# Delaying the transposes of an output projection by one unit

## The diff under test

Copies to `dsb` are still emitted right after a unit's matmuls, but the transposes, the add and the store of that unit are put on a list and emitted after the next unit's matmuls (`flush_dpend(2)` leaves the two youngest halves on the list; `flush_dpend(0)` empties it at the end). `dsb` and `xdb` get four buffers instead of two, with four load semaphores; `outb` keeps two.

```diff
-        xd_free = {0: 0, 1: 0}
-        dsb_free = {0: None, 1: None}
-        dtr_free = {0: None, 1: None}
+        xd_free = {0: 0, 1: 0, 2: 0, 3: 0}
+        dsb_free = {0: None, 1: None, 2: None, 3: None}
+        dpend = []
+        ob_ctr = [0]
+
+        def flush_dpend(keep):
+            while len(dpend) > keep:
+                sl4, th, v_d, nxd, dt0, oc0 = dpend.pop(0)
+                ob = ob_ctr[0] % 2
+                ob_ctr[0] += 1
+                kb.wait("tensor", "V", v_d)
+                kb.guard(4 + th)
+                fns = []
+                for i4 in range(4):
+                    fns.append(lambda e, o=bank(4 + th)[:, i4 * 128:(i4 + 1) * 128],
+                               i=dsb[sl4][:, i4 * 128:(i4 + 1) * 128]:
+                               e.transpose(o, i, idf[:]))
+                t_tr = t_run(fns)
+                dsb_free[sl4] = ("T", t_tr)
+                kb.wait("vector", "T", t_tr)
+                kb.wait("vector", f"yd{sl4}", nxd)
+                kb.wait("vector", f"yo{ob}", ou_free[ob])
+                v_o = kb.v(lambda e, o=outbf[ob][:], x=xdb[sl4][:], s=bank(4 + th):
+                           e.tensor_tensor(o, s, x, ALU.add))
+                xd_free[sl4] = v_o
+                kb.release(4 + th, "V", v_o)
+                kb.wait("sync", "V", v_o)
...
+                ou_free[ob] = dma("sync", f"yo{ob}", odst, view3(outbf[ob][:], 128))
...
                 for th in range(2):
-                    sl = un % 2
+                    sl4 = un % 4
                     un += 1
-                    kb.wait("sync", "V", xd_free[sl])
-                    nxd = dma("sync", f"yd{sl}", view3(xdb[sl][:], 128),
+                    kb.wait("sync", "V", xd_free[sl4])
+                    nxd = dma("sync", f"yd{sl4}", view3(xdb[sl4][:], 128),
...
                     last_v = v_d
-                    kb.wait("tensor", "V", v_d)
...
-                    t_tr = t_run(fns)
...
-                    ou_free[sl] = dma("sync", f"yo{sl}", odst, view3(outbf[sl][:], 128))
+                    dpend.append((sl4, th, v_d, nxd, dt, oc))
                 mm_free[oc] = ("V", last_v)
+                flush_dpend(2)
             gw_free[ws] = kb.cnt["T"]
 
+        flush_dpend(0)
```

More of the change, by code:

```diff
@@ L140, in build_nc @@
                      "g0", "g1", "gk0", "gk1", "gk2", "gk3", "gw0", "gw1",
-                     "yd0", "yd1", "yo0", "yo1", "gc", "gq",
[1 row of a table added]
                      "yc0", "yc1", "yc2", "yc3", "yc4", "yc5", "yc6", "yc7"]
@@ L273, in build_nc @@
         dsb = [pview(poolf, "dsb0", (128, 512), F32, 0),
-               pview(poolf, "dsb1", (128, 512), F32, 2048)]
+               pview(poolf, "dsb1", (128, 512), F32, 2048),
+               pview(poolf, "dsb2", (128, 512), F32, 12288),
+               pview(poolf, "dsb3", (128, 512), F32, 14336)]
         xdb = [pview(poolf, "xdb0", (128, 512), F32, 4096),
-               pview(poolf, "xdb1", (128, 512), F32, 6144)]
+               pview(poolf, "xdb1", (128, 512), F32, 6144),
+               pview(poolf, "xdb2", (128, 512), F32, 16384),
+               pview(poolf, "xdb3", (128, 512), F32, 18432)]
         outbf = [pview(poolf, "outb0", (128, 512), F32, 8192),
@@ L1230, in build_nc @@
         gw_free = {0: 0, 1: 0}
-        xd_free = {0: 0, 1: 0}
-        dsb_free = {0: None, 1: None}
-        dtr_free = {0: None, 1: None}
+        xd_free = {0: 0, 1: 0, 2: 0, 3: 0}
+        dsb_free = {0: None, 1: None, 2: None, 3: None}
         ou_free = {0: 0, 1: 0}
         mm_free = {0: None, 1: None}
+        dpend = []
[22 more added lines that the diff above has]
+                kb.wait("sync", "V", v_o)
+                odst = OUT[th * 512:(th + 1) * 512,
+                           dt0 * 256 + oc0 * 128: dt0 * 256 + (oc0 + 1) * 128].rearrange(
+                    "(i p) j -> p i j", p=128)
+                ou_free[ob] = dma("sync", f"yo{ob}", odst, view3(outbf[ob][:], 128))
         un = 0
@@ L1280, in build_nc @@
                     kb.wait("vector", "T", tmm)
-                    if dsb_free[sl]:
-                        kb.wait("vector", dsb_free[sl][0], dsb_free[sl][1])
-                    v_d = kb.v(lambda e, d=dsb[sl][:], s=pp[:, th * 512:(th + 1) * 512]:
+                    if dsb_free[sl4]:
+                        kb.wait("vector", dsb_free[sl4][0], dsb_free[sl4][1])
+                    v_d = kb.v(lambda e, d=dsb[sl4][:], s=pp[:, th * 512:(th + 1) * 512]:
                                e.tensor_copy(d, s))
                     last_v = v_d
-                    kb.wait("tensor", "V", v_d)
[L1287 to L1294, removed]
-                    t_tr = t_run(fns)
[L1296 to L1308, removed]
-                    ou_free[sl] = dma("sync", f"yo{sl}", odst, view3(outbf[sl][:], 128))
+                    dpend.append((sl4, th, v_d, nxd, dt, oc))
                 mm_free[oc] = ("V", last_v)
+                flush_dpend(2)
             gw_free[ws] = kb.cnt["T"]
+        flush_dpend(0)
         kb.wait("sync", "yo0", 16 * uses.get("yo0", 0))
```

## What the kernel has to compute

```python
xn = layernorm(x)
c_q = xn @ w_q_down
c_kv = xn @ w_kv_down
scores = (q_nope @ w_uk) @ c_kv.T + rope(q_rope) @ rope(k_rope).T
out_lat = softmax(causal(scores / sqrt(192))) @ c_kv
attn = (out_lat @ w_uv) @ w_out            # 32 heads of 128 -> 4096
h = einsum('nd,krd->nkr', xn, A)           # 64 experts of rank 16
ffn = einsum('nkr,kdr->nd', h * G, B) * 2  # G: softmax of the top 16
y = x + attn + ffn
```

## The kernel as it stood

| what | value |
|---|---|
| median of 3 runs | 5685.85 us (5588.15 to 5829.63) |
| profiled execution, its own time | 5482.84 us |
| its span, slowest core | 5481.3 us |
| spans of the 8 cores | 5428.2 to 5481.3 us |
| PE busy | 4696.8 us, 86% of the span |
| DVE busy | 2312.6 us, 42% |
| ACT busy | 1693.6 us, 31% |
| mean granted TensorE clock | 0.939 on the slowest core |
| chain that ended last | PE 77%, DMA 7%, DVE 7%, issue 4%, ACT 3% |

### Profiler output for the unedited kernel

The page is one execution under the profiler, slowest core; times in us unless marked ns, Lnnn a source line. Parts: engine busy times, 40 slices in busy tenths (PEclk is TensorE's granted clock), DMA queues, the critical chain, the costliest instruction groups (busy, mean ns, idle before and its releaser), DMA issues.

```text
span 5481.3 us, 78995 instructions; the slowest of 8 cores (5428.2 to 5481.3 us)
## 1 busy us (share of the span) xinstructions
PE 4696.8 (86%) x27024; PEld 2209.1 (40%) x27024; DVE 2312.6 (42%) x4604; ACT 1693.6 (31%) x3075; POOL 100.4 (2%) x194
## 2 busy tenths in 40 slices
PE   1879854688858999999999999999999999688888
PEld 1434321344433444444444444444444444233333
DVE  3110022444424555556555555655555555211111
ACT  4100000444513444444444444444444444100000
POOL 0000000000000000000000000000000000000000
PEclk7989976899978999999999999999999999899999
DMA  4325622332345202220220000000000000333332
GB/s 131 63 52 101 125 43 54 128 135 110 127 121 78 51 14 38 51 47 5 51 51 13 1 13 13 1 12 13 13 1 13 13 5 1 138 100 107 102 108 80
DMA packets 151798, 318.09 MB, mean 58 GB/s; under 512 B 36736, under 2 KB 110720, under 8 KB 133440
## 3 DMA queue, kind: packets, MB, share of 16 engines
q0 software_dynamic: 24672, 137.38, 13.0%
q1 hardware_dynamic: 126752, 175.66, 9.5%
HBM read 363.59 MB, written 85.98 MB: 82 GB/s over the span
## 4 chain that ended last, share of the span: by engine, by line
PE 77%; DMA 7%; DVE 7%; issue 4%; ACT 3%; DVEq 2%; ACTq 0%; SPq 0%; POOL 0%; POOLq 0%
PE ps L1025 18%; PE ps L950 17%; PE ps L1261 8%; PE ps L454 6%; PE ps L712 5%; PE ps L956 5%; PE ps L1003 4%; PE ps L716 2%; DMA qnope_scr<-qn_stg 2%; PE ps L1269 2%; PE ps L604 2%; PE ps L959 1%; DVEq L61 1%; DMA xbuf<-xown 1%; DVE stats L968 1%
## 5 line engine op out<-in xcount | busy, mean ns | idle before, releaser
L950 PE MATMUL ps<-ckvfm,qlat 128*128 128x512 bf16 x4608 | 1110.2, 382 | 53.6 <-ACT probsb L989 30.4
L1025 PE MATMUL ps<-ckvtm,probsT 128*128 128x512 bf16 x4608 | 1102.1, 380 | 15.6 <-DVE stats L968 7.6
L989 ACT ACTIVATE probsb<-ps,stats 128x1024 bf16<-128x1024 f32 (+1 forms) x640 | 652.3, 1019 | 517.8 <-DVE stats L968 517.8
L1025 PEld LDWEIGHTS ps<-ckvtm,probsT 128*128 128x128 bf16 x4608 | 418.5, 98 | 599.1 <-issue 174.8
L950 PEld LDWEIGHTS ps<-ckvfm,qlat 128*128 128x128 bf16 x4608 | 421.2, 98 | 494.1 <-issue 104.6
L1261 PE MATMUL ps<-attn_cat,woutb 128*128 128x512 bf16 x2048 | 484.3, 400 | 36.3 <-DMA b2b<-b_c 26.5
L973 DVE TENSOR_REDUCE stats<-ps 128x1 f32<-128x1024 f32 (+1 forms) x384 | 419.2, 1092 | 35.7 <-issue 0.9
L1003 PEld LDWEIGHTS ps<-idb,probsb 128*128 128x128 bf16 x4608 | 309.7, 98 | 154.0 <-issue 6.8
L86 ACT COPY probsT<-ps 128x1024 bf16<-128x1024 bf16 x320 | 296.3, 926 | 227.1 <-PE ps L1003 227.0
L1003 PE MATMUL ps<-idb,probsb 128*128 128x128 bf16 x4608 | 361.9, 219 | 0.0
L956 PE MATMUL ps<-krdup,qropefm 64*128 64x512 bf16 x1152 | 357.9, 382 | 0.0
(11 more groups left out here) (144 smaller groups left out, 3873.4 us busy)
## 6 DMA issues: line engine op xcount, KB each, us to landing
xbuf<-xkv SPq DMA_DIRECT2D x64, 1024.0 KB, 9.3
wout_c<-wout POOLq DMA_DIRECT2D x16, 2048.0 KB, 16.9
woutb<-wout_c POOLq DMA_DIRECT2D x16, 2048.0 KB, 8.6
xbuf<-xown SPq DMA_DIRECT2D x16, 1024.0 KB, 7.0
xdb<-xown SPq DMA_DIRECT2D x64, 256.0 KB, 3.2
out_own<-outb SPq DMA_DIRECT2D x64, 256.0 KB, 2.2
wbuf<-wqd POOLq DMA_DIRECT2D x12, 1024.0 KB, 8.4
wbuf<-wqn POOLq DMA_DIRECT2D x32, 384.0 KB, 6.0
```

The source lines that it names most:

```text
L950: st=(rc == 0): e.matmul(o, l, r, start=st, stop=False))
L989: e.activation(o, i, ACT.Exp, bias=b, accum_out=l))
L1025: e.matmul(o, l, r, start=st, stop=sp))
```

## Expected

TensorE was taken to bound the output projection, about the last 710 us. Saving 129 us over 31 units, less 3 us for the last unit's tail, nets 126 us: 5560 us from the median of 5685.85 us, range 5430 to 5620 us.

## Timing with the edit

The kernel now needs 2.8% less time.

The changed kernel is faster: the ratio of its time to that of the kernel before is 0.9724, with a 95% interval of 0.9705 to 0.9744, so it saves 2.8%. Its median over 10 runs is 5339.21 us. The median of the kernel before, 5757.74 us over its 10 runs, is no measure of the gain, because many of its runs had the cores of one die at a lower granted clock; the ratio leaves those runs out, and 0.9724 of the 5685.85 us from which the prediction started is 5529 us. The profiled executions agree: the spans of the slowest cores are 5481.3 us before and 5337.2 us after, 144.1 us or 2.6% apart, which lies inside that interval.

What follows compares the result with a forecast made beforehand.

Steps and rivals of the forecast that it cites:

- The waits: Output projection: TensorE's waits for VectorE's copies to SBUF, 100.4 us over 64 halves, go; the transposes stay.
- The clock: Output projection: without the pause TensorE runs at full rate, the 64 first matmuls taking 13.81 us, not 15 to 15.5.
- The size: Output projection: 18.66 us for a unit, saving 4.17 us for 31 units, 129 us; net 126 us, 2.2%.
- The transposes: TensorE in the output projection: transposes stay, at 44.3 / 32 = 1.38 us for each unit.
- The last unit's tail: End of the output projection: grows by an estimated 3 us, as the store of the unit before comes later.
- the clock would still fall after each run of transposes: Output projection: only the waits are won, some 94 us, 1.7%, so 5592 us; chance of within 2% 0.32.
- the weights would come due late: Output projection: 14 later refills each cost TensorE 26.5 us, 245 us more, 5931 us; chance of slower by over 2% 0.02.
- The starting point: Whole kernel: forecast taken from the median of 5685.85 us; the profiled run took 5482.84 us, three runs spread over 240 us.

## Looking back

### Why the prediction was right, and where it was short

The main cause is the order of TensorE's instructions: the transposes of a unit no longer stand between its last matmul and the next unit's first one, so TensorE does not wait for VectorE's copies. That took 99.1 us of waits out of TensorE's stream (100.4 us before, 1.3 us after). The instructions themselves are busy for 42.9 us less (matmuls over `attn_cat` from 484.3 to 452.3 us, transposes from 44.3 to 33.4 us). Together these are 142.0 of the 144.1 us by which the span shrank. Of the 42.9 us some 35 are the clock, which no longer fell without the pauses: with the pauses filled by useless matmuls and the waits kept, the same two groups were busy for 34.8 us less. Another 6.8 us come from the transposes running eight at a time: in runs of four, at a clock of 1.00, they are busy for 40.2 us, in runs of eight for 33.4. With the delay alone, and the two buffers of the kernel before, the span was 5338.8 us, against 5337.2 us with the whole change; with the four buffers alone and the old order it was 5469.2 us, with 92.9 us of waits.

**The waits.** The prediction said that they would go and the transposes stay. It held: from 4770 to 5320 us TensorE is busy for all 550 us.

**The clock.** The prediction said that the clock is low for a while after the pause and would not fall without it. It read this from the uneven lengths of the same 64 matmuls, 13.81 us in some units and 15 to 15.5 us in others, and from a granted clock of 0.95 in the stage beside 0.99 in the attention stage. The windows of the kernel before show the place, one unit that started low and the next that did not (stretch and length in us; busy us and count of PE, PEld, DVE, ACT, POOL; granted clock; DMA share; GB/s):

```profile
5016.50:5020.70 4.20, 1.09 (x8) 0.88 (x9) 1.98 (x3) 0.00 (x0) 0.00 (x0) 1.00 0.10 32
5020.70:5024.40 3.70, 3.70 (x12) 1.39 (x11) 0.69 (x1) 0.00 (x0) 1.05 (x2) 0.54 0.86 230
5024.40:5036.20 11.80, 11.80 (x56) 5.33 (x55) 0.00 (x0) 0.00 (x0) 0.00 (x0) 1.00 0.60 229
...
5044.10:5047.80 3.70, 3.70 (x20) 1.69 (x19) 0.69 (x1) 0.00 (x0) 0.00 (x0) 1.00 0.38 107
```

In the 4.20 us between two units TensorE was busy for 1.09 us. Then it ran 3.70 us at 0.54, that is nearly all of it at the lower level of 1.2 GHz, and got through 12 matmuls; where the clock had not fallen the same time held 20. When useless matmuls filled the pauses of the kernel before, with every wait for the copies kept, the stage ran at 1.00 on all eight cores and the span fell by 37.8 us. So the pause causes the low clock, and neither the DMA traffic (a share of 0.34 there, 0.33 before) nor the transposes do. Why it fell in 21 of 31 units and not in all of them, no run shows.

The Trainium skill, in "TensorE: Matmul & The Clock Gate", section "A second HAM failure mode: psum-queue depth-cycling", tells of a kernel in which short idle times between groups of matmuls make the clock swing between its two levels, at a price paid between the bursts. This trace agrees: 0.54 and 1.00 in neighbouring stretches.

**The size.** The prediction had 18.66 us for a unit without pauses, a net saving of 126 us and 2.2%; measured are 18.14 us, 144.1 us in the span and 2.8% in the ratio. (The 126 us come from an execution of 5482.84 us, of which they are 2.3%.) The direction and the mechanism were right, and the terms that were off are these:

- The transposes were taken at 1.38 us a unit, the 44.3 us busy before divided by 32. That busy time contained transposes at the low clock (a group of four took 0.63 us at one place and 1.09 us at another), and it counted two separate groups of four, each with an end of its own that the profile models. Eight in one run took 1.04 us, and the chain passes over them in 0.88 us. This makes 0.50 us a unit, 15.5 us over 31 steps, and is most of the shortfall.
- The last unit's tail was to grow by 3 us. It shrank: from the end of the last matmul to the end of the span it was 10.1 us before (5481.3 - 5471.17) and is 9.05 us after (5337.2 - 5328.15). No row gave the 3 us. The estimate saw that the end of the last unit has to wait for the store ahead of it, and it does: VectorE's last adds wait 1.76 us for `outb`. It missed that the last add had waited 3.45 us for a late residual load, which is now issued a unit ahead. The first of these lines is of the kernel before, the second of the kernel after:

```profile
5478.03 0.69 DVE L1301 TENSOR_TENSOR outb<-ps,xdb 128x512 f32<-128x512 f32 x1 [3.45 <-DMA xdb<-xown]
...
5332.57 1.44 DVE L1260 TENSOR_TENSOR outb<-ps,xdb 128x512 f32<-128x512 f32 x2 [1.76 <-DMA out_own<-outb]
```

**The rivals.** That the clock would still fall after each run of transposes, for 5592 us, did not happen: it is 1.00. That the weights would come due late did not happen either: the stage moves 125 GB/s in place of 100, `woutb` lands 8.8 us after its issue in place of 8.6, and the one long wait for `b2b` is 26.7 us in place of 26.5.

**The starting point.** The time of 5339.21 us lies below the range of 5430 to 5620 us. The range was drawn around a forecast that starts from the median of 5685.85 us, while the 126 us were worked out from an execution of 5482.84 us; from there they lead to 5356.84 us, 0.3% over the measured time. Taken by the ratio, 0.9724 of 5685.85 us is 5529 us, which lies inside the range.

### What to carry to other kernels

When one engine hands a result to another and takes it back in the same loop body (matmul, copy, transpose), emit the second visit one iteration later, and price the change by the idle time in front of the returning instruction. Then look whether the same instruction has two durations in the stage: if its slower form follows a pause, the pause costs more than its length, here some 35 us of slower instructions beside 99.1 us of waiting. Count the buffers after the order is chosen: the delay needed no more of them than the old order had, once the delayed half was emitted ahead of the new copies.

### What was not expected of the hardware

- A single pause did not lower the clock. With both copies emitted ahead of the transposes, TensorE stood still once in each unit for some 1.1 us, 35.8 us in all, and the granted clock stayed at 1.00. With two pauses in each unit, of 1.23 and 1.89 us with four transposes between them, it was 0.95. Whether the number of the pauses or their length makes the difference, no run shows. So about two thirds of the gain, 31 x (22.83 - 19.62) = 99.5 of 145.4 us by the distance of the units, was there by putting VectorE's second copy ahead of its first add, with no delay at all (that kernel had the four buffers, which with the old order moved the units by 0.44 us).
- With 416 useless matmuls in TensorE's pauses the kernel's span was 37.8 us shorter, some 35 us of it by the clock.
- With the four buffers and the old order the waits were 92.9 us and not 100.4, 7.5 us less over 64 of them, some 0.12 us each: in one unit 1.12 and 1.78 us in place of 1.23 and 1.89. The rewritten helper has one wait fewer on TensorE ahead of each group of transposes (the one on `dtr_free`). That this wait costs the time is argued from the code; no run took it away by itself.
